# VectorE's small work between the graph stage and the expert stage moved beside other work, and the expert search in three parts

**Profiler page.** How to read it: one execution, slowest core, us unless ns; L and a number is a source line. 1 busy time by engine, 2 the same in 40 slices (tenths; PEclk the granted TensorE clock), 3 DMA queues, 4 the chain that set the end, 5 groups by cost and what they waited for, 6 DMA issues and landing times.

```text
span 1485.4 us, 32480 instructions
## 1 busy us (share of the span) xinstructions
PE 1182.2 (80%) x9941; PEld 784.6 (53%) x9941; DVE 1210.7 (82%) x2083; ACT 989.2 (67%) x2087; POOL 630.5 (42%) x561
## 2 busy tenths in 40 slices
PE   3038507999999999999999999962699999999400
PEld 2025304555555555555555555651588887888300
DVE  7999997788777878877788786479688887888598
ACT  5737885667666676676766666611588887888376
POOL 2000006455465554545546452000377776777300
PEclk8569858999999999999999999975899999999755
DMA  9002351221122222212222220394399999999796
GB/s 253 0 24 87 99 172 57 83 74 47 52 82 82 74 82 73 68 34 79 82 74 82 78 77 12 122 386 168 113 314 334 322 327 321 323 318 326 256 414 249
DMA packets 128344, 230.99 MB, mean 156 GB/s; under 512 B 30772, under 2 KB 94155, under 8 KB 123924
## 3 DMA queue, kind: packets, MB, share of 16 engines
q1 hardware_dynamic: 112266, 182.91, 35.6%
q0 software_dynamic: 14656, 45.91, 9.3%
q10 hardware_dynamic: 1330, 1.05, 0.4%
HBM read 114.07 MB, written 58.24 MB: 116 GB/s over the span
## 4 chain that ended last, share of the span: by engine, by line
PE 71%; DVE 22%; DMA 4%; issue 1%; SPq 1%; ACT 1%; POOL 0%; ACTq 0%; DVEq 0%; POOLq 0%
PE ps L1334 37%; PE ps L1442 10%; PE ps L1324 10%; PE ps L1454 9%; DVE keys L697 5%; DVE keys L696 4%; PE ps L1429 2%; DMA arena<-xb_d 1%; PE ps L1377 1%; DVE arena L723 1%; DVE stats L672 1%; DVE keys L713 1%; DVE keys L714 1%; DVE arena L1046 1%; DMA arena<-in_src_dram 1%
## 5 line engine op out<-in xcount | busy, mean ns | idle before, releaser
L1334 PE MATMUL ps<-arena 128*128 128x512 f16 x2548 | 654.6, 379 | 0.0
L1164 ACT ACTIVATE arena<-ps 128x512 f16<-128x512 f32 x637 | 376.0, 597 | 213.5 <-PE ps L1324 210.1
L773 DVE TENSOR_TENSOR arena<-kp,arena 128x1664 f16<-128x1664 f16 x196 | 235.6, 1202 | 95.1 <-ACT arena L1157 61.3
L1334 PEld LDWEIGHTS ps<-arena 128*128 128x128 f16 x2548 | 221.9, 98 | 153.1 <-issue 0.8
L1324 PEld LDWEIGHTS ps<-arena 128*128 128x128 f16 x2548 | 196.0, 98 | 141.9 <-DVE arena L773 3.8
L1324 PE MATMUL ps<-arena 128*128 128x128 f16 x2548 | 246.4, 219 | 3.3 <-DVE arena L773 3.3
L773 DVE TENSOR_TENSOR arena<-listed,arena 128x1664 f16<-128x1664 f16 x196 | 238.4, 1216 | 0.0
L1220 ACT ACTIVATE arena<-ps,b1s 128x128 f32<-128x128 f32 x452 | 180.5, 449 | 66.5 <-DVE arena L1010 40.2
L402 POOL DMA_INDIRECT xr<-yn_d,token x113 | 127.7, 1130 | 151.2 <-DVE target L992 116.6
L368 POOL TENSOR_TENSOR xr<-arena,listed 128x256 f32<-128x256 f32 x49 | 35.5, 725 | 312.7 <-DVE arena L787 312.7
L1454 PE MATMUL ps<-arena 128*128 x904 | 165.5, 326 | 0.6 <-DVE arena L1010 0.4
(11 more groups left out here) (269 smaller groups left out, 1564.8 us busy)
## 6 DMA issues: line engine op xcount, KB each, us to landing
keys<-arena SPq DMA_DIRECT2D x109, 512.0 KB
keys<-in_L_ffn_w_dram SPq DMA_DIRECT2D x32, 512.0 KB, 6.3
ws_d<-keys SPq DMA_DIRECT2D x16, 1024.0 KB, 5.0
arena<-ws_d SPq DMA_DIRECT2D x16, 1024.0 KB, 19.8
arena<-in_L_ffn_b_dram SPq DMA_DIRECT2D x113, 128.0 KB
arena<-y_d SPq DMA_DIRECT2D x101, 128.0 KB, 2.4
y_d<-arena SPq DMA_DIRECT2D x49, 128.0 KB, 1.8
xb_d<-xr SPq DMA_DIRECT2D x49, 128.0 KB, 1.7
```

The source lines that it names most:

```text
L773: last = V.tensor_tensor(hot[:, part, :].rearrange("p g (v w) -> p g v w", w=4), values.rearrange("p (g v w) -> p g v w", g=1, w=4).to_bro ...
L1164: A.activation(aT[:, g, :], ps[:, (u * NG + g) % 3, :], ACT.Copy).then_inc(s_at, 1)
L1334: last = T.matmul(ps[:, 3 + u, :], aT[:, g, j * 128:(j + 1) * 128], yk[:, g * 4 + j, :], start=g == j == 0, stop=g == NG - 1 and j == 3)
```

**Starting point.**

| what | value |
|---|---|
| time, median of 3 | 1490.02 us (1488.65 to 1491.49) |
| the profiled execution's own time, and its span | 1487.6 us, 1485.4 us |
| busy PE, DVE, ACT, POOL, whole span | 80%, 82%, 67%, 42% |
| 940 to 972 us: PE busy, DVE busy, granted clock | 31.01 us, 17.39 us, 1.00 |
| 972 to 984 us | 9.42 us, 11.50 us, 0.97 |
| 984 to 992 us | 7.65 us, 5.24 us, 0.50 |
| 1003.5 to 1023 us | 0.19 us, 18.43 us, 0.59 |
| 1023 to 1031 us | 0.85 us, 7.38 us, 0.50 |
| 1031 to 1055 us | 14.45 us, 22.01 us, 0.86 |
| copy L909, scan L911, subtraction L912 | 1.79, 3.42, 1.79 us |

**Reference program.**

```python
x = x + gnn(layernorm(x), src, dst, W1, b1, W2, b2)     # 6250 rows of 256, 200000 edges
# then, on all 6250 rows:
n = layernorm(x)
gate_logits = n @ gate_w + gate_b                       # 256 -> 16 experts
topk_vals, topk_idx = top_k(gate_logits, 2)
topk_w = softmax(topk_vals)
h = relu(einsum('bsh,ehf->bsef', n, w1) + b1)           # 256 -> 512, each expert
expert_out = einsum('bsef,efh->bseh', h, w2) + b2       # 512 -> 256
moe = sum(topk_w * take(expert_out, topk_idx))
x = x + layernorm(n + moe) * gamma + beta
```

**Patch.**

`add_rows` of the last tile goes behind the update of the round's state. The copy of the weights' norms, ScalarE's two roots, the biases' transpose and the sum of squares, and VectorE's `expert_scales` go from behind the places into the loop over the 49 tiles. The search covers tiles 0 to 15, 16 to 31 and 32 to 48 (before: 0 to 31 and 32 to 48), and the logits use PSUM banks 2, 3 and 2 again. The copy of the counts out of PSUM is gone: four scans read the four banks, and the subtraction does too. The experts of the chunks are compared across 128 partitions and packed by one small matmul whose powers of 16 GpSimd prepares.

```diff
@@ -394,8 +391,11 @@
 
             pool.wait_ge(s_x1, rounds * NT + TU)
             apart(pool)
-            P.iota(started, pattern=[[128, NCH], [0, X]], base=0, channel_multiplier=0,
-                   allow_small_or_imprecise_dtypes=True).then_inc(s_erowi, 1)
+            P.memset(powers, 0.0).then_inc(s_erowi, 1)
+            for f in range(PER):
+                pool.wait_ge(s_erowi, f + 1)
+                P.affine_select(out=powers, in_=powers, compare_op=ALU.not_equal, fill=float(X ** f),
+                                base=-f, pattern=[[-PER, NW]], channel_multiplier=1).then_inc(s_erowi, 1)
...
@@ -819,7 +819,6 @@
                         elif u == 2:
                             weight_lows(r, e)
                         add_rows(r * NT + S, S, u)
-                add_rows(r * NT + NT - 1, NT - 1, 0)
...
+                dve.wait_ge(s_self, r * NT + NT + TU)
+                apart(dve)
                 then(V.tensor_scalar(state[:, 1:2], state[:, 1:2], 1.0, None, ALU.add))
...
                 then(V.tensor_scalar(idx[:, :], runs[:, :], rowbase[0:R, 0:1], None, ALU.add))
+                add_rows(r * NT + NT - 1, NT - 1, 0)
                 mark().then_inc(s_next, 1)
 
             moments(s_ln2, rounds * NT, s_var2)
...
                 if part == 0:
                     if k == 0:
-                        link(V.tensor_tensor(values, ps[0:NP, bank, 0:n * X].rearrange("p (t e) -> p t e", e=X), over_tiles(gb[:, :], n), ALU.add))
+                        part_sum = V.tensor_tensor(values, ps[0:NP, bank, 0:n * X].rearrange("p (t e) -> p t e", e=X), over_tiles(gb[:, :], n), ALU.add)
+                        part_sum.then_inc(s_logits, 1)
+                        dve.wait_ge(s_logits, a // 16 + 1)
                     link(V.tensor_reduce(best[:, k, these], values, AX.X, ALU.max))
...
+            def expert_scales():
+
+                dve.wait_ge(s_root, 2)
+                link(V.tensor_scalar(bound[:, 0:X], bound[:, 0:X], 16.5, bound[:, X:X + 1], ALU.mult, ALU.add))
+                link(V.tensor_scalar(bound[:, 0:X], bound[:, 0:X], 1e-20, None, ALU.max))
+                link(V.tensor_scalar(expo[:, 0:X], bound[:, 0:X].bitcast(i32), 0x7F800000, None, ALU.bitwise_and))
+                link(V.tensor_scalar(up2[:, :].bitcast(i32), expo[:, 0:X], -1.0, 268.0 * 2 ** 23, ALU.mult, ALU.add))
+                after(V.tensor_scalar(down2[:, :].bitcast(i32), up2[:, :].bitcast(i32), -1.0, 254.0 * 2 ** 23, ALU.mult, ALU.add))
+                link(V.tensor_scalar(downE[:, :].bitcast(i32), upE[:, :].bitcast(i32), -1.0, 254.0 * 2 ** 23, ALU.mult, ALU.add))
+                downs = downE[:, :].rearrange("p (e a) -> p e a", a=2)
+                after(V.scalar_tensor_tensor(b1T[:, :, HA], up2[:, :], 1.0 / UP, downs[:, :, 0], ALU.mult, ALU.mult))
+                after(V.tensor_tensor(b1T[:, :, HA + 1], down2[:, :], downs[:, :, 1], ALU.mult))
+                dve.wait_ge(s_b1T, 1)
+                join()
+                V.tensor_tensor(b1T[:, :, 0:HA], ps[:, 3, 288:288 + X * HA].rearrange("p (e a) -> p e a", a=HA),
+                                up2[:, :].rearrange("p (e a) -> p e a", a=1).to_broadcast([128, X, HA]), ALU.mult).then_inc(s_scales, 1)
+
             dve.wait_ge(s_split, rounds * (16 * X) + 16)
             apart(dve)
             for t in range(NT):
                 evacuate(t, t % len(GB), t < len(GB))
-                if t == NT - 13:
-                    dve.wait_ge(s_lg, 32)
-                    dve.wait_ge(s_con2, 7)
-                    dve.wait_ge(s_gw, 32)
-                if NT - 13 <= t < NT - 3:
-                    highest(0, 32, 2, (t - NT + 13) // 5, (t - NT + 13) % 5)
+                if t == 2:
+                    V.tensor_copy(bound[:, 0:X], power[:, :].rearrange("p (e a) -> p e a", a=2)[:, :, 0]).then_inc(s_bound, 1)
+                if t == 11:
+                    expert_scales()
+                for q, start_ in ((0, 20), (1, 36)):
+                    if t == start_:
+                        dve.wait_ge(s_lg, 16 * q + 16)
+                        dve.wait_ge(s_con2, 7)
+                        dve.wait_ge(s_gw, 32)
+                    if start_ <= t < start_ + 10:
+                        highest(16 * q, 16 * q + 16, 2 + q, (t - start_) // 5, (t - start_) % 5)
 
             dve.wait_ge(s_lg, NT)
             for k in range(2):
                 for part in range(5):
-                    highest(32, NT, 3, k, part)
+                    highest(32, NT, 2, k, part)
             V.tensor_tensor(share[:, 1, :], best[:, 1, :], best[:, 0, :], ALU.subtract).then_inc(s_gap, 1)
...
-            link(V.tensor_copy(total.rearrange("p e k -> p (e k)").rearrange("p (b n) -> p b n", b=4), ps[0:NP, 4:8, 0:KT * X // 4]))
-            flat = (total.rearrange("p e k -> p (e k)"), upto.rearrange("p e k -> p (e k)"))
-            link(V.tensor_tensor_scan(flat[1], flat[0], flat[0], 0.0, ALU.add, ALU.bypass))
-            link(V.tensor_tensor(total, upto, total, ALU.subtract))
+            four_banks = ps[0:NP, 4:8, 0:KT * X // 4]
+            by_bank = [v.rearrange("p e k -> p (e k)").rearrange("p (b n) -> p b n", b=4) for v in (upto, total, chosen)]
+            for b in range(4):
+                link(V.tensor_tensor_scan(by_bank[0][:, b, :], four_banks[:, b, :], by_bank[2][:, b, :],
+                                          by_bank[0][:, b - 1, KT * X // 4 - 1:] if b else 0.0, ALU.add, ALU.bypass))
+            link(V.tensor_tensor(by_bank[1], by_bank[0], four_banks, ALU.subtract))
...
+            link(V.scalar_tensor_tensor(reach, padend, mine[:, 0:1], onesq[0:NP, 0:X], ALU.is_le, ALU.mult, accum_out=erow))
+            V.tensor_scalar(erow, erow, X - 1, None, ALU.min).then_inc(s_start, 1)
             link(V.tensor_tensor(adjust[:, :], padend[:, :], padded[:, :], ALU.subtract))
...
             join()
-            dve.wait_ge(s_sq, rounds * (2 * X) + 1)
-            V.tensor_copy(bound[:, 0:X], power[:, :].rearrange("p (e a) -> p e a", a=2)[:, :, 0]).then_inc(s_bound, 1)
-
-            dve.wait_ge(s_erowi, 1)
-            link(V.tensor_tensor(reach, started, padend[0:1, :].rearrange("p (j e) -> p j e", j=1).to_broadcast([1, NCH, X]), ALU.is_ge))
-            after(V.memset(erowf, 0.0))
-            for f in range(PER):
-                after(V.memset(powers[:, f:f + 1], float(X ** f)))
-            join()
-            link(V.tensor_reduce(erowf[:, 0:NCH], reach, AX.X, ALU.add))
-            link(V.tensor_scalar(erowf[:, 0:NCH], erowf[:, 0:NCH], X - 1, None, ALU.min))
-            link(V.tensor_tensor(fields, erowf.rearrange("p (g f) -> p g f", f=PER),
-                                 powers.rearrange("p (g f) -> p g f", g=1).to_broadcast([1, NW, PER]), ALU.mult))
-            link(V.tensor_reduce(wordf, fields, AX.X, ALU.add))
-            V.tensor_copy(packed, wordf).then_inc(s_erow, 1)
-
-
-
-            dve.wait_ge(s_root, 2)
-            link(V.tensor_scalar(bound[:, 0:X], bound[:, 0:X], 16.5, bound[:, X:X + 1], ALU.mult, ALU.add))
-            link(V.tensor_scalar(bound[:, 0:X], bound[:, 0:X], 1e-20, None, ALU.max))
-            link(V.tensor_scalar(expo[:, 0:X], bound[:, 0:X].bitcast(i32), 0x7F800000, None, ALU.bitwise_and))
-            link(V.tensor_scalar(up2[:, :].bitcast(i32), expo[:, 0:X], -1.0, 268.0 * 2 ** 23, ALU.mult, ALU.add))
-            after(V.tensor_scalar(down2[:, :].bitcast(i32), up2[:, :].bitcast(i32), -1.0, 254.0 * 2 ** 23, ALU.mult, ALU.add))
-            link(V.tensor_scalar(downE[:, :].bitcast(i32), upE[:, :].bitcast(i32), -1.0, 254.0 * 2 ** 23, ALU.mult, ALU.add))
-            downs = downE[:, :].rearrange("p (e a) -> p e a", a=2)
-            after(V.scalar_tensor_tensor(b1T[:, :, HA], up2[:, :], 1.0 / UP, downs[:, :, 0], ALU.mult, ALU.mult))
-            after(V.tensor_tensor(b1T[:, :, HA + 1], down2[:, :], downs[:, :, 1], ALU.mult))
-            dve.wait_ge(s_b1T, 1)
-            join()
-            V.tensor_tensor(b1T[:, :, 0:HA], ps[:, 7, 448:448 + X * HA].rearrange("p (e a) -> p e a", a=HA),
-                            up2[:, :].rearrange("p (e a) -> p e a", a=1).to_broadcast([128, X, HA]), ALU.mult).then_inc(s_scales, 1)
-
+            dve.wait_ge(s_words, 1)
+            V.tensor_copy(packed, ps[0:1, 7, 0:NW]).then_inc(s_erow, 1)
 
             for g in range(GROUPS):
                 r = g % TR
@@ -1192,15 +1191,19 @@
             act.wait_ge(s_var2, 1)
...
-            with act.Fori(0, NT) as t:
-                A.activation(yn[:, DS(t, 1), :].rearrange("p a f -> p (a f)"), x_sb[:, DS(t, 1), :].rearrange("p a f -> p (a f)"),
-                             ACT.Identity, bias=shift[:, DS(t, 1)], scale=rstd[:, DS(t, 1)]).then_inc(s_yn, 1)
-            act.wait_ge(s_gap, 1)
-            A.activation(share[:, 1, :], share[:, 1, :], ACT.Exp).then_inc(s_exp, 1)
+            def rows_normalised(a, b):
+                with act.Fori(a, b) as t:
```

(44 more changed lines are left out.)

**Estimate beforehand.** One chain was taken as the bound: TensorE pacing 49 tiles, then VectorE alone up to the one-hot products. 5.4 + 1.55 - 0.45 + 7.0 = 13.5 us off 1490.0 gave 1476.5 us, between 1473.0 and 1479.8.

**Outcome.** Run time went down by 0.88%.

The changed kernel takes 1476.69 us, the median of 4 runs (1475.07 to 1479.65), against 1490.35 us for the kernel before in the same comparison (4 runs, 1488.65 to 1491.49). The ratio is 0.9912, with a 95% interval of 0.9899 to 0.9926: 13.7 us less, 0.9%. The profiled execution took 1477.55 us, with a span of 1475.8 us.

The account below looks back on a forecast made before the run.

Parts of the forecast that it names:

- The gap was forecast to shrink by 7.0 us: Between the places' end and the one-hot products, only one copy out of PSUM would be left: 7.0 us saved.
- The state update saves 1.0 us of its 3.5: Before the first transpose: the update hides in VectorE's idle time, but warm-up matmuls limit the saving to 1.0 us.
- The moved transpose and sum cost TensorE 0.6 us: In the loop over the 49 tiles: the matmuls moved there take back an estimated 0.6 us on TensorE.
- The search in pieces of 16: End of the tile loop: last logits near 986.3, not 991.73; 5.4 us saved together with the state update.
- The counts read straight from PSUM, 1.55 us saved: After the search: the counts' 1.79 us copy goes, three more scan starts cost 0.25 us; 1.55 us saved.
- The comparison and its minimum add 0.45 us: On VectorE before the one-hot products: the added comparison and minimum cost 0.45 us.
- The one-hot products, said to keep their length: On VectorE after the places: these products would take as long as before, no saving counted.
- no load of weights would hold up the chunks: Before the experts' chunks: the weights had landed long before, so no wait was counted.
- Nothing changes behind the stage: Experts' chunks and after: TensorE bounds the chunks, which the change doesn't touch; the sum has no term there.
- The way to the other side: In the 425 us of chunks: a 4% lower granted clock costs 17 us, giving 1494 us; slower got 0.01.

**Why the prediction was right, and which of its terms were off.**

**The outcome.** 1476.5 us was forecast, from 1490.0, with a range of 1473.0 to 1479.8; 1476.69 us was measured. The main cause is that the chain between the graph stage and the experts, most of it VectorE's own work, got 14.5 us shorter (124.35 to 109.87 us from the last rows of the graph stage to the first chunk's copy). Two parts carry it. The scales and packed words no longer stand between the places and the one-hot products, 7.19 us before and 0.10 us after; with that work put back alone the kernel took 1482.25 us and the gap was 7.19 us again. The gap was forecast to shrink by 7.0 us and shrank by 7.09. And the search for experts starts early enough, in pieces of 16 tiles: with it alone put back in two parts the kernel took 1482.26 us.

**The state update saves 1.0 us of its 3.5, because the warm-up matmuls start at the same point and end late.** Right: 1.16 us was saved. With 20 warm-up matmuls for 30 the first transpose came another 2.16 us sooner (7.76 to 5.60 us behind the last rows), with the granted clock still 1.00. So VectorE's chain had been made shorter than TensorE's queue of warm-up matmuls, and that queue held the rest. The one time of that kernel, 1476.91 us, shows no gain of the whole.

**The moved transpose and sum cost TensorE 0.6 us.** Right: where they stand, two of VectorE's copies are 1.37 us apart in place of 0.80 (947.96 and 949.33 us), and the kernel with them and the scales out of the loop had 42.17 us from the first transpose to the last part of the search, 0.56 less than the changed kernel's 42.73.

**The search in pieces of 16, an estimated 10.7 us of VectorE against 8 of TensorE.** The mechanism was right: over the ten tiles of the first piece VectorE took 10.71 us from copy to copy (961.29 to 972.00), and the piece cost the loop 1.1 us (13.89 us for 16 tiles) where 1.0 was said. The term was sized too small: first steps and search together gave 6.24 us (1.16 + 5.08), not 5.4. The reason is in the sum itself. On the time axis of the trace before, where the last logits came at 991.73 us, its named steps, 984.5 at 0.80 us a tile plus 1.0 for the first piece plus 0.6 for the moved matmuls less 1.0 for the earlier start, put them at 985.1 us; it set 986.3, with 1.2 us that no step accounts for. The 6.24 us saved correspond to 985.5. The 0.80 us a tile is also the pace at a granted clock of 1.00, so the sum counted the clock's part of the saving without naming it. In the kernel before, TensorE had gaps of up to 1.55 us while VectorE was behind, and the granted clock was 0.50 from 984 to 992 us, so that the last matmuls ran at 1.2 and not 2.4 GHz and the wait for the last logits was 2.65 us, 1.20 in the changed kernel. With the search in two parts again, and three more warm-up matmuls before nine of the late tiles, the clock stayed at 1.00 and the stretch from tile 36's copy to the last part of the search took 18.12 us, not 19.63 as without the added matmuls: 1.5 us of the saving is the clock, the larger rest is VectorE's time, 11.79 us in place of 16.9 to the end of its last copy.

**The counts read straight from PSUM, 1.55 us saved.** Over-sized: 1.08 us. The copy of 1.79 us is gone, but four scans of 392 values take 4.21 us from the first's start to the subtraction's (1000.29 to 1004.50) where one of 1568 took 3.46 (1005.65 to 1009.11): 0.75 us more, not 0.25. The Trainium skill, "Perfetto Trace Analysis", section "Optimizing Scalar/DVE Operations", says that each operation of VectorE has a data-access overhead of about 125 ns with PSUM against about 60 ns with SBUF, as engine-busy time, and that the latency seen in a profile is about twice this. An estimate from that alone, four of the first less one of the second, is 0.44 us busy and 0.88 us of latency. The trace shows 0.75, between the two, and the trace decides.

**The comparison and its minimum add 0.45 us.** They took 0.35 us themselves (1007.40 to 1007.75), and the stretch that holds them grew by 0.25. The one-hot products, said to keep their length, got 0.39 us shorter; the cause of that stays open. That no load of weights would hold up the chunks was right: from the list of rows to the first chunk's copy it took 6.25 us, 6.20 before.

**Nothing changes behind the stage: the chunks are not touched, and the sum has no term for the end.** This step failed. The end of the kernel, from the last chunk's result on, took 1.30 us longer, 94.83 against 93.53 us. The scales' two roots now come before the softmax's exponential, so ScalarE leaves the stage with the exponential's table, and the first root of the last stage loads its own, 1.28 us, while VectorE waits 5.23 us for it in place of 3.95. The Trainium skill, "ScalarE: Activation LUTs", section "What ACT_TABLE_LOAD costs", has 1283 ns for a load, which this trace shows too (1.28 us), and some 1380 ns of drain on top; here the wait grew by 1.28 us and no more. With one unused root right behind the exponential the load fell into ScalarE's idle time, the wait was 3.95 us and the end 93.66 us; the times of whole kernels (1479.81 us, ratio to before 0.9914) don't resolve it. In four traces with the scales moved and no such root the end is 94.7 to 95.1 us, in the three with the scales in their old place 93.5 to 93.7.

**The way to the other side, a lower granted clock or late loads in the chunks.** It didn't come. The granted clock of the chunks is 0.99 in both traces. They took 333.42 us against 332.52, and the eight traces lie between 332.5 and 334.9 us, so 0.9 us is inside what one trace differs from another. But the kernel before has the shortest of the eight, with one trace each; how much of the 0.9 us belongs to the change stays open.

**Why the total fitted.** In part by luck. 14.5 us saved in the stage, less 1.3 lost at the end and 0.9 in the chunks, is 12.3 us between two traces; 13.7 was measured between medians of runs that lie up to 4.6 us apart for one kernel, and the other 1.4 us have no row of their own. The forecast's 13.5 came from a search that was under-sized by 0.8, scans over-sized by 0.5, a comparison over-sized by 0.2, one-hot products that gave 0.4 unforeseen, and a missing 1.3 us at the end, which largely offset each other.

**What to carry to other kernels.**

Ask of each moved instruction of ScalarE which table it leaves behind, and who uses ScalarE next: here two roots moved in front of an exponential cost 1.28 us some 400 us later, and one unused root in ScalarE's idle time removed that cost from the end. Work that stands alone on the chain is worth its full length when it fits into the gaps of an engine that another one paces, and a long piece late in a pipelined loop costs twice, by its own time (5.1 us here) and by the clock that the starved TensorE loses (1.5 us). When one engine's work is taken off a start, look at what else is queued there: ten warm-up matmuls were worth 2.16 us at the start of the transposes, the hidden state update 1.16.

**What the runs showed of the hardware that was not expected.**

Four scans of 392 values out of PSUM took 4.21 us, one scan of 1568 values out of SBUF 3.46 us. TensorE's granted clock stayed at 1.00 with 21 matmuls of 512 columns ahead of the transposes as well as with 31. It fell to 0.50 after TensorE had idled between tiles behind a late VectorE, for up to 1.55 us at a time, and three added matmuls before nine of the tiles kept it at 1.00 and made the stretch 1.5 us shorter although they add work. A load of ScalarE's table on the chain lengthened VectorE's wait by 1.28 us, its own length.
